# Second-layer statistics taken from the evacuation's sums and from ScalarE's squares, in a two-layer convolution kernel

## The chip, the cores and the metric

One Trainium2 chip, one core of it. The time is that of the device for one execution, in microseconds (us), and the median of several executions is taken. Engines: PE (TensorE, matmuls), DVE (VectorE), ACT (ScalarE), POOL (GpSimd), SP (SyncE, which issues the DMAs).

## The reference

The input x is 16 images of 32 channels and 256x256 points in float32. Two layers follow each other, each with a normalisation ahead and a residual:

```python
# layer 0: diff conv (x, dh, dw features) + spectral conv, on the group-normalised x
x = x + _L0_conv_ref(_gn(x), L0_conv_conv_w, L0_conv_conv_b, L0_conv_w1r, ...)
# layer 1: 3x3 convolution with padding 1, on the group-normalised result
x = x + _L1_conv_ref(_gn(x), L1_conv_weight, L1_conv_bias)
```

`_gn` has 16 groups of two channels: it subtracts the mean over (2 channels, 256, 256) and divides by the root of the variance plus 1e-5. So layer 1 of an image can start only when the mean and the variance of that image's layer-0 result are known. In layer 0, `dw` is the difference to the right neighbour, and it is zero in the last column.

## The kernel before

The kernel has a first part (spectra and mixing of modes) that ends at about 980 us, a short setup, and the part `images`, which takes the rest and which the change touches. `images` goes through the 16 images b in order. The 128 partitions are 4 rows (j) by 32 channels. An image is 16 chunks k of 16 rows, that is 128x1024 elements (4 row groups of 256 points) each.

For each chunk and layer the work is:

- ACT, `produce(a, b, k)`: an Identity activation of the chunk with per-partition scale and bias into `hn` (float32; two buffers), then a cast into the high half of a ring `win[a]` (float16). In layer 0 a second, 4-element activation doubles the last column, as column 256 of `hn`, so that the difference there is zero.
- POOL, `low(a, b, k)`: `hn` minus the high half, into the low half of `win[a]`. ACT may produce chunk n + 2 only when POOL is done with chunk n.
- DVE, `skew(a, b, k)`: two or three copies on 64 partitions from `win` into the ring `mid`, shifted by a row group.
- PE, `layer0` or `layer1`: two half-chunks p = 2k and 2k + 1 of matmuls out of `win` and `mid` into three pairs of PSUM banks. The second half of chunk k needs chunk k + 1 skewed. The 4-chunk ring lets ACT produce chunk k when the convolution of chunk k - 4 is done.
- DVE, `evacuate(a, b, k)`: residual plus scaled PSUM, in place (`freed` is signalled).
- DVE, `row_statistics(b, k)`, in layer 0 only: two `bn_stats` on the chunk.

The queues are written out by hand. PE does layer 0 of b from half-chunk 6 on, then half-chunks 0 and 1 of layer 0 of b + 1, then two small matmuls `mean(b, 0)` and `mean(b, 1)`, which sum over the group's partitions, then half-chunks 2 to 5 of b + 1, then layer 1 of b. Between chunks of layer 1, PE also does the inverse transforms (`invert`) of image b + 2, which ACT casts and DVE subtracts.

DVE at the end of layer 0 does, in `statistics`: `bn_aggr` of 32 records, the mean for PE, the skew of chunk 2 of b + 1, the variance for PE, then `meanwhile` (the evacuation of chunk 0 of b + 1 and the skew of its chunk 3), and then, once ACT has taken the root, eight small operations that give `sc1`, the scale and bias of layer 1. ACT waits for `sc1` and produces layer 1. The chunks 0 to 2 of b + 1 have their `row_statistics` during layer 1 of b. Chunks 0 to 3 of an image lie in `xe` (two buffers), the others in `x1`.

The last image (b = 15) has no image behind it. The images 2 to 13 run in a loop of two images a turn. In the setup, SP issues 28 small loads of weights and constants while POOL clears `win` and `mid`.

## Time and profile before

| what | us |
|---|---|
| median of 3 runs | 3449.05 (3448.94 to 3452.0) |
| profiled execution, own time | 3458.96 |
| its span, first to last instruction | 3457.1 |
| PE busy | 2802.7 (81%) |
| DVE busy | 2978.5 (86%) |
| ACT busy | 2132.8 (62%) |
| POOL busy | 1658.8 (48%) |

The durations in the rows below are those of the profiled execution, which took 9.9 us more than the median; a sum made from them is made against its own time. Busy shares are averages over all stages of the kernel.

### The profile page before, as it was taken

The numbers are of one execution on the slowest core, as the hardware profiler recorded it, in microseconds if no ns is written. First come the engines' busy times: TensorE is split into PE (matmuls) and PEld (weight loads), VectorE is DVE, ScalarE is ACT, GpSimd is POOL, SyncE is SP. The second block draws the span as 40 slices with busy tenths as digits, with TensorE's granted clock in tenths as the row PEclk, the third lists the DMA queues.
The fourth block names the chain that finished last, engine by engine and source line by source line (L and its number), as shares of the span: only waits on it lengthen the run. The fifth ranks groups of instructions, "written<-read, shape, count | busy, mean of one in ns | idle before, by whom it ended". The sixth has DMA issues, their size and how long they took to land.

```text
span 3457.1 us, 100457 instructions
## 1 busy us (share of the span) xinstructions
PE 2802.7 (81%) x40520; PEld 1792.0 (52%) x40520; DVE 2978.5 (86%) x5744; ACT 2132.8 (62%) x2593; POOL 1658.8 (48%) x648
## 2 busy tenths in 40 slices
PE   3777767762328999999988999998999999899997
PEld 3766666752213546455454545545454554546555
DVE  7999999954459999999899899989889998989885
ACT  5888888867736555565555556555555655556544
POOL 4777777750034444444444444444444444444544
PEclk9877777675558999999999999999999999999998
DMA  6666666627754356373544627264462736447254
GB/s 199 202 200 200 198 204 197 208 68 131 142 87 86 88 117 155 62 186 70 140 109 95 164 55 186 68 140 111 93 164 56 186 69 137 111 93 172 63 136 99
DMA packets 491724, 453.34 MB, mean 131 GB/s; under 512 B 45141, under 2 KB 488917, under 8 KB 491222
## 3 DMA queue, kind: packets, MB, share of 16 engines
q1 hardware_dynamic: 491222, 446.36, 52.8%
q8 instruction: 349, 5.72, 0.7%
q14 instruction: 153, 1.25, 0.1%
HBM read 294.73 MB, written 142.61 MB: 127 GB/s over the span
## 4 chain that ended last, share of the span: by engine, by line
issue 28%; POOL 24%; DVE 9%; PE 8%; ACT 1%; POOLq 0%; DVEq 0%; ACTq 0%
POOL im_win L877 24%; PE ps L1162 5%; DVE im_mid L1006 4%; DVE im_x L991 2%; DVE im_bs L998 1%; PE ps L1143 1%; PE ps L1135 1%; DVE im_gi L977 1%; PE ps L1127 1%; PE ps L1178 1%; DVE im_xe L991 0%; POOLq L876 0%; ACT im_win L922 0%; ACT im_hn L919 0%; ACT im_gi L929 0%
## 5 line engine op out<-in xcount | busy, mean ns | idle before, releaser
L877 POOL TENSOR_TENSOR im_win<-im_hn,im_win 128x1028 f16<-128x1028 f32 (+1 forms) x512 | 1108.4, 2167 | 1319.5 <-ACT im_win L922 1315.2
L1162 PE MATMUL ps<-im_mid,im_lw 128*32 128x512 f16 x9792 | 1042.0, 370 | 103.6 <-DVE im_mid L1006 93.0
L1006 DVE COPY im_mid<-im_win 64x2080 f16<-64x2080 f16 (+2 forms) x1152 | 1019.2, 894 | 26.0 <-POOL im_win L877 17.9
L1162 PE MATMUL ps<-im_win,im_lw 128*32 128x512 f16 x9216 | 1035.8, 383 | 0.0
L1162 PEld LDWEIGHTS ps<-im_mid,im_lw 128*32 128x32 f16 x9792 | 674.2, 96 | 458.4 <-DVE im_mid L1006 121.7
L259 POOL TENSOR_TENSOR sp_lo<-sp_xt,sp_hi 128x2048 f16<-128x2048 f32 x128 | 522.2, 4080 | 225.2 <-DVE sp_hi L412 182.6
L922 ACT CAST im_win<-im_hn 128x1028 f16<-128x1028 f32 (+1 forms) x512 | 536.9, 1049 | 16.3
L991 DVE SCALAR_TENSOR_TENSOR im_x<-ps,im_q,im_x 128x1024 f32<-128x1024 f32 x384 | 492.8, 1283 | 41.7 <-PE ps L1162 30.3
L913 ACT ACTIVATE im_hn<-im_x,im_scc 128x1024 f32<-128x1024 f32 x192 | 238.5, 1242 | 357.6 <-PE ps L1143 333.1
L1162 PEld LDWEIGHTS ps<-im_win,im_lw 128*32 128x32 f16 x9216 | 455.2, 97 | 2.3
L1143 PE MATMUL ps<-im_win,im_lw 128*64 128x512 f16 x1536 | 443.1, 398 | 9.2 <-DVE im_mid L1006 9.2
L1143 PE MATMUL ps<-im_mid,im_lw 128*64 128x512 f16 (+1 forms) x1728 | 444.8, 372 | 0.0
L1135 PE MATMUL ps<-im_win,im_lwr 128*128 128x512 f16 x1536 | 435.7, 394 | 0.2 <-POOL im_win L877 0.2
L919 ACT ACTIVATE im_hn<-im_x,im_sc 128x1024 f32<-128x1024 f32 x192 | 238.8, 1244 | 213.9 <-PE ps L1162 213.9
L1127 PE MATMUL ps<-im_iw,im_gi 128*128 128x256 f16 x2048 | 328.4, 285 | 29.3 <-issue 23.2
L340 DVE BATCH_NORM_STATS2 sp_st<-sp_xt 128x6 f32<-128x512 f32 x512 | 336.0, 679 | 8.9 <-DMA sp_xt<-in_x_dram 8.9
L475 PE MATMUL ps_y<-sp_th,sp_hi 128*128 128x66 f16 x4096 | 302.9, 221 | 21.7 <-issue 12.9
L475 PEld LDWEIGHTS ps_y<-sp_th,sp_hi 128*128 128x128 f16 x4096 | 304.8, 124 | 23.0 <-issue 13.6
L278 ACT ACTIVATE sp_xt<-sp_xt,sp_sn 128x1024 f32<-128x1024 f32 x256 | 305.1, 1254 | 0.0
L475 PE MATMUL ps_y<-sp_th,sp_lo 128*128 128x66 f16 x2048 | 295.3, 222 | 0.0
L1127 PEld LDWEIGHTS ps<-im_iw,im_gi 128*128 128x128 f16 x2048 | 166.0, 101 | 244.6 <-issue 166.4
L991 DVE SCALAR_TENSOR_TENSOR im_xe<-ps,im_q,im_xe 128x1024 f32<-128x1024 f32 x128 | 164.2, 1283 | 135.4 <-PE ps L1143 108.5
(128 smaller groups left out, 3641.6 us busy)
## 6 DMA issues: line engine op xcount, KB each, us to landing
sp_xt<-in_x_dram SPq DMA_DIRECT2D x128, 1024.0 KB, 6.0
im_x<-in_x_dram SPq DMA_DIRECT2D x384, 256.0 KB, 5.0
out_dram<-im_x SPq DMA_DIRECT2D x384, 256.0 KB, 4.8
im_xe<-in_x_dram SPq DMA_DIRECT2D x128, 256.0 KB, 4.8
out_dram<-im_xe SPq DMA_DIRECT2D x128, 256.0 KB, 4.0
modes<-sp_xi SPq DMA_DIRECT2D x256, 32.0 KB, 4.2
modes_scratch<-mx_g SPq DMA_DIRECT2D x16, 512.0 KB, 8.5
im_gm<-modes_scratch SPq DMA_DIRECT2D x32, 256.0 KB, 6.1
```

The costliest lines, as they stand in the source:

```text
L259: nc.gpsimd.tensor_tensor(lo[q % 2][:], xt[q][:], hi[q % NHI][:], ALU.subtract).then_inc(lo_out, 1)
L278: last = nc.scalar.activation(v, v, ACT.Identity, bias=sn[:, 1, q, g:g + 1], scale=sn[:, 0, q, g:g + 1])
L340: ins = nc.vector.bn_stats(st[:, c, :], xt[q][:, c].rearrange("p a w -> p (a w)"))
L475: last = nc.tensor.matmul(o, part[:, c, hh, wh * P:(wh + 1) * P], th[:, hl, hh, :], start=(k == 0), stop=(k == 5))
L877: nc.gpsimd.tensor_tensor(win[a][:, 1, g0:g0 + GC, X0:X0 + W + 1 - a], hn[h][:, :, 0:W + 1 - a], win[a][:, 0, g0:g0 + GC, X0:X0 + W + 1 - ...
L922: nc.scalar.copy(win[a][:, 0, g0:g0 + GC, X0:X0 + wd], hn[h][:, :, 0:wd]).then_inc(hi_out, 1)
L991: nc.vector.scalar_tensor_tensor(out=at, in0=ps[:, bank:bank + 2, :].rearrange("p a w -> p (a w)"), scalar=q[:, a:a + 1], in1=at, op0=ALU. ...
L1006: last = nc.vector.tensor_copy(to, of)
L1127: nc.tensor.matmul(ps[:, bank, W * i:W * (i + 1)], gi[par][:, r:r + J, :].rearrange("p h o -> p (h o)"), iw[:, hl, :], start=(i == hl == 0 ...
L1135: nc.tensor.matmul(ps[:, bank, W * at:W * (at + count)], lwr[:, wl].rearrange("p m o -> p (m o)"), rhs, start=False, stop=False, skip_grou ...
L1143: last = nc.tensor.matmul(ps[64 * half:64 * half + 64, bank, W * at:W * (at + count)], lw0[:, wl, half].rearrange("p m o -> p (m o)"), rhs ...
L1162: last = nc.tensor.matmul(ps[32 * j:32 * j + 32, bank, W * at:W * (at + count)], lw1[:, wl, j, dx, :], rhs, start=(dx == wl == xl == at == 0),
```

## The change

- `row_statistics` (bn_stats) and `bn_aggr` go. The evacuation of layer 0 gets an accumulating output that gives each chunk's sum per partition (`ssum`).
- ACT gets `squares(b, k)`: a Square activation of the evacuated chunk, with the first layer's scale and a bias that centres it, into a scratch tile, whose accumulating output gives each chunk's sum of squares (`ssq`).
- DVE's `statistics` works out mean and variance from `ssum` and `ssq` by small operations; the rest of it is as before.
- ACT's 4-element activation for the last column goes; POOL copies the last column of both halves of `win[0]` after its subtract, behind a wait on that subtract.
- Places of the squares on ACT: chunk k - 4 behind `produce(0, b, k)`; chunk 15 ahead of `produce(0, b + 1, 3)`; chunks 0 to 2 of b + 1 in layer 1 of b behind k = 4, 5, 6; for the first image all three ahead of `produce(0, 0, 4)`.
- Setup: 4 more small loads (`ncb`), one more DVE operation; `scales` on ACT gets a second small operation per image.

```diff
-                nc.gpsimd.tensor_tensor(win[a][:, 1, g0:g0 + GC, X0:X0 + W + 1 - a], hn[h][:, :, 0:W + 1 - a],
-                                        win[a][:, 0, g0:g0 + GC, X0:X0 + W + 1 - a], ALU.subtract
-                                        ).then_inc(lo_out, 1)
+                nc.gpsimd.tensor_tensor(win[a][:, 1, g0:g0 + GC, X0:X0 + W], hn[h][:],
+                                        win[a][:, 0, g0:g0 + GC, X0:X0 + W], ALU.subtract
+                                        ).then_inc(lo_out if a else edge, 1)
+                if a == 0:
+
+                    pool.wait_ge(edge, NC * b + k + 1)
+                    pool.sem_inc(stepped_p, 1)
+                    nc.gpsimd.tensor_copy(win[0][:, :, g0:g0 + GC, X0 + W:X0 + W + 1],
+                                          win[0][:, :, g0:g0 + GC, X0 + W - 1:X0 + W]).then_inc(lo_out, 1)
...
-                    nc.scalar.activation(hn[h][:, :, 0:W], src, ACT.Identity, bias=t, scale=s).then_inc(h_out[0], 1)
-
-                    nc.scalar.activation(hn[h][:, :, W:W + 1], src[:, :, W - 1:W], ACT.Identity,
-                                         bias=t, scale=s).then_inc(h_out[0], 1)
-                    act.wait_ge(h_out[0], 2 * (NC * b + k) + 2)
+                    nc.scalar.activation(hn[h][:], src, ACT.Identity, bias=scc[par][:, 1:2], scale=scc[par][:, 0:1]
+                                         ).then_inc(h_out[0], 1)
...
+            def squares(b, k, par):
+                wait(act, sq_out, NC * b + k)
+                act.wait_ge(freed, unit(0, b, k)[0] + 1)
+                nc.scalar.activation(junk[:], place(par, k), ACT.Square, bias=scc[par][:, 2:3], scale=scc[par][:, 0:1],
+                                     accum_out=ssq[:, k:k + 1]).then_inc(sq_out, 1)
...
             def body(b, par, more, inverts):
                 for k in range(EC + RING - 1, NC):
                     produce(0, b, k, par)
+                    squares(b, k - RING, par)
                 if more:
                     scales(b + 1, 1 - par)
-                    for k in range(EC):
+                for k in range(EC - 1):
+                    if more:
                         produce(0, b + 1, k, 1 - par)
+                    squares(b, k + NC - RING, par)
+                squares(b, NC - 1, par)
+                if more:
+                    produce(0, b + 1, EC - 1, 1 - par)
                 act.wait_ge(mean_out, 2 * b + 2)
...
                 for k in range(NC):
                     produce(1, b, k, par)
+                    if more and EC <= k < 2 * EC - 1:
+                        squares(b + 1, k - EC, 1 - par)
...
-                    in1=at, op0=ALU.mult, op1=ALU.add).then_inc(freed, 1)
-
-            def row_statistics(b, k, par):
-                dve.wait_ge(freed, unit(0, b, k)[0] + 1)
-                for h in range(2):
-                    last = nc.vector.bn_stats(bs[:, 2 * k + h, :],
-                                              place(par, k)[:, 2 * h:2 * h + 2].rearrange("p g w -> p (g w)"))
-                last.then_inc(bn_out, 1)
+                    in1=at, op0=ALU.mult, op1=ALU.add, accum_out=None if a else ssum[:, k:k + 1]).then_inc(freed, 1)
...
-                nc.vector.tensor_copy(pad[:], bs[:, 0, 0:1])
-                nc.vector.bn_aggr(mv[:], bs[:].rearrange("p n s -> p (n s)")).then_inc(own, 1)
+                n = 1.0 / (2 * NC * 512)
+                dve.wait_ge(freed, unit(0, b, NC - 1)[0] + 1)
+
+                nc.vector.tensor_reduce(sums[:, 0:1], ssum[:], AX_X, ALU.add).then_inc(own, 1)
+                nc.vector.reciprocal(ris[:], scc[par][:, 0:1]).then_inc(own, 1)
                 dve.wait_ge(own, m + 1)
+                nc.vector.tensor_scalar(mv[:, 0:1], sums[:, 0:1], n, None, ALU.mult).then_inc(own, 1)
+                dve.wait_ge(own, m + 3)
                 nc.vector.tensor_tensor(mc[:], mv[:, 0:1], b3p[:], ALU.subtract).then_inc(mean_in, 1)
+                nc.vector.tensor_scalar(mh[:], mv[:, 0:1], scc[par][:, 0:1], scc[par][:, 2:3], ALU.mult, ALU.add
+                                        ).then_inc(own, 1)
+                dve.wait_ge(sq_out, NC * b + NC)
+                nc.vector.tensor_reduce(sums[:, 1:2], ssq[:], AX_X, ALU.add).then_inc(own, 1)
+                dve.wait_ge(own, m + 4)
+                nc.vector.tensor_scalar(mh[:], mh[:], mh[:, 0:1], None, ALU.mult).then_inc(own, 1)
+                dve.wait_ge(own, m + 6)
+                nc.vector.scalar_tensor_tensor(out=vh[:], in0=sums[:, 1:2], scalar=n, in1=mh[:], op0=ALU.mult,
+                                               op1=ALU.subtract).then_inc(own, 1)
+                dve.wait_ge(own, m + 7)
+                nc.vector.tensor_scalar(mv[:, 1:2], vh[:], ris[:, 0:1], ris[:, 0:1], ALU.mult, ALU.mult).then_inc(own, 1)
...
+                    sp.dma_start(ncb[s], cb.rearrange("(c u) -> c u", u=1)).then_inc(loaded, 16)
```

## Rows read from the trace of the kernel before

**Rows 1.** Windows: stretch, us; busy of PE, PEld, DVE, ACT, POOL; granted clock, DMA

```profile
1982.00:2034.00 52.00, 50.51 (x343) 22.68 (x341) 50.97 (x69) 33.10 (x40) 27.29 (x13) 1.00 0.47 92
2034.00:2056.00 22.00, 15.52 (x140) 7.02 (x144) 17.64 (x28) 9.57 (x10) 9.54 (x4) 0.84 0.01 1
2056.00:2112.00 56.00, 55.84 (x1051) 38.49 (x1047) 53.93 (x54) 35.90 (x34) 25.13 (x12) 1.00 0.61 142
```

**Rows 2.** Timeline of PE, layer 0: first and last of 24 half-chunk starts

```profile
1985.22 0.61 PE L1127 MATMUL ps<-im_iw,im_gi 128*128 128x256 f16 x4
...
2030.47 0.61 PE L1127 MATMUL ps<-im_iw,im_gi 128*128 128x256 f16 x4
```

**Rows 3.** Timelines of ACT and DVE, one chunk of layer 0

```profile
2001.16 1.24 ACT L913 ACTIVATE im_hn<-im_x,im_scc 128x1024 f32<-128x1024 f32 x1 [1.41 <-PE ps L1143]
...
2002.72 1.05 ACT L922 CAST im_win<-im_hn 128x1028 f16<-128x1028 f32 x1
...
2003.38 1.28 DVE L991 SCALAR_TENSOR_TENSOR im_x<-ps,im_q,im_x 128x1024 f32<-128x1024 f32 x1
...
2005.90 1.46 DVE L1006 COPY im_mid<-im_win 64x2080 f16<-64x2080 f16 x3
```

**Rows 4.** Groups of instructions by form: count, busy us, mean ns, idle before

```profile
L998 DVE BATCH_NORM_STATS2 im_bs<-im_x 128x6 f32<-128x512 f32 x384 | 247.0, 685 | 6.7
...
L915 ACT ACTIVATE im_hn<-im_x,im_scc 128x4 f32<-128x4 f32 x192 | 72.8, 379 | 0.0
...
L1015 DVE BATCH_NORM_AGGREGATE im_mv<-im_bs 128x2 f32<-128x192 f32 x16 | 16.2, 1011 | 0.0
...
L1267 POOL MEMSET im_mid<- 128x8320 f16 x2 | 14.0, 7046 | 0.0
...
L1362 POOL MEMSET const-float32-0.0<- 128x1 f32 x1 | 0.1, 98 | 0.3 <-issue 0.3
```

**Rows 5.** Timelines of ACT and PE at an image's boundary, in order of time

```profile
2028.67 1.25 ACT L913 ACTIVATE im_hn<-im_xe,im_scc 128x1024 f32<-128x1024 f32 x1 [1.38 <-PE ps L1143]
...
2035.07 0.59 PE L1185 MATMUL ps_s<-im_mc,mats 128*128 128x1 f32 x2 [2.56 <-DVE im_mc L1017]
...
2036.85 0.59 PE L1185 MATMUL ps_s<-im_vv,mats 128*128 128x1 f32 x2 [1.20 <-DVE im_vv L1024]
...
2040.85 1.24 ACT L919 ACTIVATE im_hn<-im_xe,im_sc 128x1024 f32<-128x1024 f32 x1 [3.11 <-DVE im_sc L1042]
2042.12 1.04 ACT L922 CAST im_win<-im_hn 128x1024 f16<-128x1024 f32 x1
...
2048.58 0.39 PE L1162 MATMUL ps<-im_mid,im_lw 128*32 128x512 f16 x1 [1.38 <-DVE im_mid L1006]
...
2053.56 0.39 PE L1162 MATMUL ps<-im_mid,im_lw 128*32 128x512 f16 x1 [2.84 <-DVE im_mid L1006]
```

**Rows 6.** Timeline of DVE at the same boundary

```profile
2031.12 1.27 DVE L991 SCALAR_TENSOR_TENSOR im_x<-ps,im_q,im_x 128x1024 f32<-128x1024 f32 x1
...
2037.91 1.47 DVE L1006 COPY im_mid<-im_win 64x2080 f16<-64x2080 f16 x3
2039.41 0.16 DVE L1029 TENSOR_SCALAR im_hv<-ps_s 128x1 f32<-128x1 f32 x1
```

**Rows 7.** Timelines of SP and DVE in the setup, of PE in the first image

```profile
984.69 0.64 SPq L1254 DMA_DIRECT2D im_b3p<-in_L_conv_bias_dram  x1
...
1003.23 6.54 DVE L1302 COPY su_t<-su_c 128x64 f32<-128x64 f32 x1
...
1080.35 0.64 PE L1143 MATMUL ps<-im_win,im_lw 128*64 128x512 f16 x1 [6.27 <-DVE im_mid L1006]
```

**Rows 8.** Timelines of DVE, POOL and PE at the end of layer 1

```profile
2113.07 5.08 DVE L1006 COPY im_mid<-im_win 64x2080 f16<-64x2080 f16 x3
...
2113.30 2.34 POOL L877 TENSOR_TENSOR im_win<-im_hn,im_win 128x1028 f16<-128x1028 f32 x1 [0.44 <-ACT im_win L922]
...
2118.21 0.39 PE L1162 MATMUL ps<-im_mid,im_lw 128*32 128x512 f16 x1 [1.99 <-DVE im_mid L1006]
```

More of the change, by code:

```diff
@@ L934, in scales @@
             def scales(b, par):
-                nc.scalar.copy(scc[par][:], sc0[:, b, :] if isinstance(b, int) else
+                nc.scalar.copy(scc[par][:, 0:2], sc0[:, b, :] if isinstance(b, int) else
                                sc0[:, bass.ds(b, 1), :].rearrange("p u t -> p (u t)")).then_inc(scc_out, 1)
-                act.wait_ge(scc_out, b + 1)
+                act.wait_ge(scc_out, 2 * b + 1)
+                nc.scalar.activation(scc[par][:, 2:3], scc[par][:, 0:1], ACT.Identity, bias=scc[par][:, 1:2],
+                                     scale=ncb[:, 0:1]).then_inc(scc_out, 1)
+                act.wait_ge(scc_out, 2 * b + 2)
             def body(b, par, more, inverts):
@@ L963, in _ @@
                 invert(1, i, 1)
+            for k in range(EC - 1):
+                squares(0, k, 0)
             for k in range(EC, EC + RING - 1):
```

58 lines of the change are left out of this document (30 added, 28 removed).

## The prediction

> **What bounds the kernel now.** I read the page first: DVE is busy 86% of the span and PE 81%, ACT 62%, POOL 48%. An average over stages does not say which of the two ends last, so I cut one image out of the steady part of the last kernel stage by windows [rows 1]. In the layer-0 stretch (1982 to 2034) PE is busy 50.5 of 52 us and DVE 51.0; in layer 1 (2056 to 2112) PE is busy 55.8 of 56. Between them lies a boundary of 22 us in which PE is busy only 15.5 us, at a mean granted clock of 0.84. The reader is to see that a change of DVE's load can pay only where PE stands still.
>
> Is PE in layer 0 held by DVE? The timeline of PE says no [rows 2]: the 24 half-chunks between the two rows shown start 1.967 us apart, (2030.47 - 1985.22)/23, with no wait between them, 3.93 us a chunk. DVE needs the same [rows 3]: the evacuation starts at 2003.38, two bn_stats lie between (0.685 us each, [rows 4]), and the skew ends at 2005.90 + 1.46 = 2007.36, 3.98 us after. So DVE follows PE with no gap and falls a little behind; freeing it leaves PE's 3.93 us as they are. The 21.9 us of bn_stats per image (32 x 0.685) are not the gain.
>
> The place where DVE does hold PE is the boundary [rows 5, 6]. ACT shows when the last convolution of layer 0 is done: it was waiting for it and starts at 2028.67; call that T, about 2028.6. DVE, behind, evacuates the same chunk only at 2031.12. Then come bn_stats, bn_aggr, the two mean matmuls (PE waits 2.56 and 1.20 us), a skew, and the normalisation, ready for ACT at 2040.85 = T + 12.25. From there ACT, POOL and DVE make the first rows of layer 1, and PE, which has meanwhile done four half-chunks of the next image, waits 1.38 and then 2.84 us. What starts layer 1 is the moment at which ACT gets its scale; the two mean waits lie ahead of a wait that is there anyway.
>
> **The change, part by part.** (1) bn_stats leaves DVE: no wait of PE goes in the stages, but the backlog of 2.5 us at T goes, since evacuation and skew alone are 1.28 + 1.46 = 2.7 us of 3.93.
> (2) The evacuation of layer 0 also gives sums. No row shows an accumulating DVE instruction. Bounds: 0, and a second pass over the chunk, 1.28 us [rows 3]; nearer lies one more small operation, 0.16 us as the one at 2039.41 [rows 6]; I take 0.1. It matters only after T, since DVE now has 1.2 us to spare per chunk. The Trainium skill, "VectorE: DVE Perf Modes", section "Two Vector instructions with no wait between them", says that an operation which also writes its accumulator is two instructions; by it the small operation is there in full, and the sum 15 x 0.06 = 0.9 us worse.
> (3) ACT loses the 4-element column operation (0.379 us, [rows 4]; 0.29 us of start-to-start time, since a cast starts 1.27 us after its activation where there is none [rows 5] and 1.56 us where there is one [rows 3]) and gains a Square of 128x1024, 1.24 us like the Identity of that shape, plus an accumulator read c of 0 to 0.38 us, the latter as the column operation; I take 0.25. ACT now waits 1.41 us per layer-0 chunk for PE [rows 3]; after, a chunk is 1.27 + 1.05 + 1.24 + 0.25 = 3.8 us of 3.93 at most, less what neighbours overlap. It still hides behind PE; without that cover (c above 0.37, or 0.55 with an overlap of 0.1 at two seams) it would cost 13 chunks times the excess per image.
> (4) POOL copies the last column after its subtract, behind a wait on itself. Bounds: 0.1 us (the one-element memset, [rows 4]) and 2.1 us (POOL's subtract of a whole chunk); eight elements are nearest to the memset, and with the waits I take p = 0.3. In layer 0 POOL is busy 27.3 of 52 us in 13 subtracts [rows 1], 2.1 us each, with 1.9 us idle per chunk. What is queued behind the wait is only the next subtract.
> (5) The statistics chain: out go the copy and bn_aggr (1.01 us, [rows 4]), in come two reduces of 16 elements, a reciprocal and five scalar operations at some 0.16 us each, about 0.6 us behind the evacuation for the mean and 0.65 us behind the last square for the variance.
> (6) The last square is put ahead of the next image's chunk 3 on ACT. That chunk now waits for it, and DVE's skew of chunk 3 stands ahead of the normalisation in DVE's queue. This is what is late next.
>
> The new boundary, from T: evacuation to T+1.45; Square and read to T+2.9; ACT activation and cast of chunk 3 to T+5.2; POOL 2.1 and p, to T+7.7; DVE skew of three copies 1.47 (as the row of 2037.91 [rows 6]) to T+9.2; the normalisation and hand-over, 1.45 us as before (2039.4 to 2040.85), to T+10.65. The other branch is shorter: variance at T+3.6, skew 2 to T+5.1, second mean asked for at T+5.5 (before T+8.2), next evacuation to T+6.9. So the gain is 12.25 - 10.65 = 1.6 us at each of 15 boundaries, 24 us. The last image has no next chunk; there the chain goes from bn_stats 1.29, copy and bn_aggr 1.1 to a Square with read 1.5 and small operations, 0.9 us less.
>
> Once each: ACT does three squares ahead of chunk 4 of the first image, and PE is waiting for just that chunk's skew, 6.27 us until 1080.35 [rows 7]: 3 x 1.4 = 4.2 us lost. Setup gets four small loads on SP, 0.64 us to issue each as its neighbour of the same shape [rows 7], and one DVE link. They delay DVE's first step by 2.5 us, but DVE stands there behind POOL's memsets in any case: its copy of 128x64 takes 6.54 us [rows 7] beside memsets of 7.0 us [rows 4]. I count 0.6 us; without the cover 2.7.
>
> Sum: -24.0 - 0.9 + 4.2 + 0.6 = -20.1 us on the profiled execution's own 3458.96 us (span 3457.1), which stood 9.9 above the median. On the median: 3449 - 20 = 3429, say 3430.
>
> **Ports.** At the end of layer 1 [rows 8] DVE's skew of the last chunk, three copies which alone take 1.47 us, lasts 5.08 us because POOL's subtracts lie between them (one takes 2.34 us instead of 2.1), and PE waits 1.99 us until 2118.21. Now POOL's subtract may start 0.29 us earlier, at 2113.01 instead of 2113.30, and the first copy starts at 2113.07: a tie. If POOL wins, each copy stands behind it and PE starts 0.6 to 2.3 us later; if DVE wins, the small copy takes a turn that a subtract had, and PE starts up to 1.5 us earlier. I put 0 in the sum and keep both ends.
> The Trainium skill, "SBUF — State Buffer", section "Who interferes with whom", says that a DVE copy in a two-port mode and GpSimd lock each other out for a whole instruction, by order of issue; by it the tie goes to POOL, and the worse end holds. The trace agrees, with a subtract and copies that lengthen each other.
>
> **The rivals.** A, the clock (other side). PE's short waits go and one of 4.5 us stands ahead of layer 1 (T+14, four half-chunks after the second mean, to T+18.4, 1.6 us ahead of today's 2048.58). In the boundary now, 0.16 x 22 = 3.5 us of full clock are lost, so some 7 us pass at 1.2 GHz; most fall on half-chunks with a wait behind them, which costs nothing. If they move behind the start of layer 1, the 2.9 us wait there hides some, and 4 us at half speed cost 2.0 us per boundary: 15 x (2.0 - 1.6) + 3.9 = +10, 3459. It decides from 1.35 us lost per boundary, (24 - 3.9)/15. For it: a wait in one piece as long as this is not there today. Against: with the 2.56 us wait goes what stands ahead of today's low level.
> B, the ports fall to POOL each time: 15 x (2.3 - 1.6) + 3.9 = +14, 3463; decides from the same 1.35 us. Against: only a hair decides and DVE is queued there already.
> C, the ports fall to DVE, and the last wait of layer 1 shrinks by 1.5 us: 22 us more, 3408.
> D, the change shortens nothing: c and p (or a slower evacuation, which counts once in the chain) together are 1.3 us above what I took. Then 15 x 0.3 cancels against the start: 3449; at p's far bound 3456. For it: these are unseen prices on the one chain that matters. Against: small operations on the three engines took 0.1 to 0.4 us.
>
> **How the numbers follow.** Forecast 0.46, with its own range 3422 to 3440 (c and the accumulator at 0 and at a small operation, and p 0.2 us off, move 15 x 0.5 us). A 0.15, B 0.08, C 0.12, D 0.19. About 0.2%, 7 us, is what a measurement tells from no change. Faster by more: forecast, C and a little of D, 0.60; within: most of D and the near side of A, 0.22; slower: A and B, 0.18. The range 3408 to 3460 holds the forecast, D and A, reaches to C, and leaves out B and what lies past C, somewhat under 0.2.
>
> **What would show it.** In the profile after: the last evacuation starts 0.05 us after PE's end; PE's waits for the means fall from 2.56 and 1.20 us to none and about 1; ACT's first activation of layer 1 starts at T + 10.7; the wait of PE ahead of layer 1 grows to 4 or 5 us; half-chunks of layer 0 stay at 1.967 us; ACT's Square is about 1.24 us with a small read behind it. I am wrong if ACT's chunk exceeds 3.93 us, if the POOL copy takes a microsecond, if the granted clock is low inside layer 1, or if the skew at its end takes more than 5.1 us.

## The result and the profile after

The changed kernel takes 3408.1 us (3404.3 to 3415.0) against 3450.5 us for the kernel before beside it: a ratio of 0.987, with an interval of 0.9851 to 0.9889. That is 42 us less, twice the 20 us of the forecast, and the time of rival C. A second measurement of the same kernel on another chip gave 0.9871 (0.9849 to 0.9893). The profiled execution took 3415.01 us (span 3413.1) against 3458.96, 44.0 us less; the rows below are of that one.

**The end of layer 1** answers to [rows 8]. Timelines of DVE and POOL in the changed kernel; the columns are start, duration, engine and line, and in brackets the wait ahead of it:

```profile
2099.54 3.13 DVE L1027 COPY im_mid<-im_win 64x2080 f16<-64x2080 f16 x3
2102.70 1.28 DVE L1019 SCALAR_TENSOR_TENSOR im_x<-ps,im_q,im_x 128x1024 f32<-128x1024 f32 x1
...
2099.48 2.54 POOL L885 TENSOR_TENSOR im_win<-im_hn,im_win 128x1024 f16<-128x1024 f32 x1 [0.23 <-ACT im_win L931]
2102.19 0.33 POOL L892 COPY im_win<-im_win 128x8 f16<-128x8 f16 x1 [0.17 <-POOL im_win L885]
2102.46 2.06 POOL L885 TENSOR_TENSOR im_win<-im_hn,im_win 128x1024 f16<-128x1024 f32 x1
```

The three copies take 3.13 us instead of 5.08, because POOL's small copy (0.33 us) and the wait for it stand where the next subtract stood; DVE's third copy gets in between: it starts at 2102.36, ahead of the next subtract at 2102.46, and takes 0.31 us, where before it took 2.16 us beside the second subtract. POOL is first here, by 0.06 us (2099.48 and 2099.54), and that did no harm. PE no longer waits here. Before, 14 images lost 1.99 us each at this place and one more 0.49 us, 28 us together. The groups of PE's waits over the whole kernel (us in total, times, longest), first of before, then of after, hold these 28 us among the 38.8 by which the waits for `mid` in layer 1 fall; the second mean's wait, 19.7 us before, has grown:

```profile
PE ps L1162 <- DVE im_mid L1006: 93.0, 52, 9.3
```

```profile
PE ps L1193 <- DVE im_mid L1027: 54.2, 23, 9.1
PE ps_s L1216 <- DVE im_vv L1059: 52.1, 16, 4.8
```

**The boundary** answers to [rows 5, 6]. It is best read from the start of the next image's first half-chunk, 2028.51 before and 2014.97 after (T lies 0.1 us behind it). Kernel before, PE:

```profile
2028.51 0.61 PE L1127 MATMUL ps<-im_iw,im_gi 128*128 128x256 f16 x4
```

Changed kernel, DVE, POOL, ACT, PE:

```profile
2013.78 1.87 DVE L1013 TENSOR_TENSOR im_gm<-im_gm,im_dc 1x32 f32<-1x32 f32 x1
2015.58 1.26 DVE L1019 SCALAR_TENSOR_TENSOR im_x<-ps,im_q,im_x 128x1024 f32<-128x1024 f32 x1
...
2018.98 1.40 DVE L1027 COPY im_mid<-im_win 64x2080 f16<-64x2080 f16 x2
...
2020.60 1.91 DVE L1059 SCALAR_TENSOR_TENSOR im_vv<-im_dm,im_mv 128x1 f32<-128x1 f32 x1
...
2023.64 1.47 DVE L1027 COPY im_mid<-im_win 64x2080 f16<-64x2080 f16 x3
...
2013.54 2.07 POOL L885 TENSOR_TENSOR im_win<-im_hn,im_win 128x1024 f16<-128x1024 f32 x1 [1.55 <-ACT im_win L931]
...
2020.50 2.00 POOL L885 TENSOR_TENSOR im_win<-im_hn,im_win 128x1024 f16<-128x1024 f32 x1 [4.51 <-ACT im_win L931]
2022.67 0.22 POOL L892 COPY im_win<-im_win 128x8 f16<-128x8 f16 x1 [0.17 <-POOL im_win L885]
...
2018.12 1.23 ACT L925 ACTIVATE im_hn<-im_xe,im_scc 128x1024 f32<-128x1024 f32 x1
...
2026.57 1.24 ACT L928 ACTIVATE im_hn<-im_xe,im_sc 128x1024 f32<-128x1024 f32 x1 [3.12 <-DVE im_sc L1077]
...
2014.97 0.61 PE L1158 MATMUL ps<-im_iw,im_gi 128*128 128x256 f16 x4
...
2018.90 0.38 PE L1216 MATMUL ps_s<-im_mc,mats 128*128 128x1 f32 x2
...
2022.57 0.58 PE L1216 MATMUL ps_s<-im_vv,mats 128*128 128x1 f32 x2 [3.29 <-DVE im_vv L1059]
...
2034.16 0.39 PE L1193 MATMUL ps<-im_mid,im_lw 128*32 128x512 f16 x1 [0.65 <-DVE im_mid L1027]
...
2038.99 0.61 PE L1193 MATMUL ps<-im_mid,im_lw 128*32 128x512 f16 x1 [2.69 <-DVE im_mid L1027]
```

ACT's first activation of layer 1 comes 11.60 us after that half-chunk's start, 12.34 before: 0.74 us gained, not 1.6. Two tiny DVE operations have grown, while a subtract of POOL runs beside each: L1013 takes 1.87 us (0.18 before) and L1059 1.91 us (0.22 before, where no subtract lay beside it). From the second mean to layer 1's second half-chunk it is 16.42 us, 16.71 before.

**Layer 0 and layer 1** answer to [rows 1]. Windows of the changed kernel (busy of PE, PEld, DVE, ACT, POOL; granted clock, DMA):

```profile
1976.00:2012.00 36.00, 36.00 (x246) 16.30 (x243) 24.05 (x39) 32.76 (x39) 21.02 (x20) 1.00 0.39 75
2012.00:2040.00 28.00, 21.38 (x154) 9.28 (x156) 23.74 (x44) 15.46 (x17) 13.68 (x8) 0.86 0.01 1
2040.00:2098.00 58.00, 58.00 (x1079) 44.80 (x1071) 49.58 (x48) 39.38 (x39) 23.80 (x12) 0.98 0.59 137
```

PE is busy throughout this stretch of layer 0 at a granted clock of 1.00, with DVE at 24 of 36 us where it had 51 of 52, and the half-chunks still start 1.967 us apart. DVE's relief of nearly a third bought nothing there. The new operations by form:

```profile
L936 ACT ACTIVATE im_junk<-im_x,im_scc 128x1024 f16<-128x1024 f32 x192 | 237.6, 1238 | 48.4 <-DVE im_x L1019 48.3
L936 ACT ACTIVATION_READ_ACCUMULATOR im_junk<-im_x,im_scc 128x1 f32 x192 | 35.8, 186 | 0.0
L1019 DVE DVE_READ_ACCUMULATOR im_x<-ps,im_q,im_x 128x1 f32 x192 | 15.6, 81 | 0.0
L892 POOL COPY im_win<-im_win 128x8 f16<-128x8 f16 x256 | 69.4, 271 | 42.7 <-POOL im_win L885 42.7
L1059 DVE SCALAR_TENSOR_TENSOR im_vv<-im_dm,im_mv 128x1 f32<-128x1 f32 x16 | 29.0, 1810 | 0.6
```

**The first image** answers to [rows 7]: PE waits for the skew of chunk 4 as forecast, 4.0 us longer than the 6.27 of before.

```profile
1080.04 0.64 PE L1174 MATMUL ps<-im_win,im_lw 128*64 128x512 f16 x1 [10.23 <-DVE im_mid L1027]
```

### The profile page after: what moved, and what is told of

The parts are those of the page before. It is cut to its first block, busy times and chain, and to the rows that moved or that the text cites. A ratio compares the mean times of both kernels' runs of the same rounds, so it can differ in the third digit from the quotient of the medians.

```text
span 3413.1 us, 101389 instructions
## 1 busy us (share of the span) xinstructions
PE 2791.7 (82%) x40520; PEld 1876.8 (55%) x40520; DVE 2642.6 (77%) x5585; ACT 2381.2 (70%) x2865; POOL 1702.3 (50%) x904
## 4 chain that ended last, share of the span: by engine, by line
issue 25%; POOL 24%; PE 14%; DVE 4%; ACT 1%; POOLq 1%; ACTq 0%
POOL im_win L885 23%; PE ps L1193 8%; DVE im_mid L1027 3%; PE ps L1174 2%; PE ps L1166 2%; PE ps L1158 1%; POOL im_win L892 1%; PE ps L1209 1%; DVE im_x L1019 1%; POOLq L884 0%; DVE im_xe L1019 0%; ACT im_gi L944 0%; ACT im_win L931 0%; DVE im_vv L1059 0%; POOLq L890 0%
## 5 line engine op out<-in xcount | busy, mean ns | idle before, releaser
L885 POOL TENSOR_TENSOR im_win<-im_hn,im_win 128x1024 f16<-128x1024 f32 x512 | 1084.7, 2120 | 1190.4 <-ACT im_win L931 1190.1
L1027 DVE COPY im_mid<-im_win 64x2080 f16<-64x2080 f16 (+2 forms) x1152 | 959.7, 842 | 54.1 <-POOL im_win L885 40.6
L1193 PEld LDWEIGHTS ps<-im_mid,im_lw 128*32 128x32 f16 x9792 | 743.8, 97 | 349.7 <-DVE im_mid L1027 73.7
L931 ACT CAST im_win<-im_hn 128x1024 f16<-128x1024 f32 x512 | 535.5, 1046 | 16.2
L1158 PE MATMUL ps<-im_iw,im_gi 128*128 128x256 f16 x2048 | 325.2, 283 | 33.7 <-issue 27.6
```

Of the source, the lines that this page charges most:

```text
L885: nc.gpsimd.tensor_tensor(win[a][:, 1, g0:g0 + GC, X0:X0 + W], hn[h][:], win[a][:, 0, g0:g0 + GC, X0:X0 + W], ALU.subtract).then_inc(lo_ou ...
L931: nc.scalar.copy(win[a][:, 0, g0:g0 + GC, X0:X0 + W], hn[h][:]).then_inc(hi_out, 1)
L1027: last = nc.vector.tensor_copy(to, of)
L1158: nc.tensor.matmul(ps[:, bank, W * i:W * (i + 1)], gi[par][:, r:r + J, :].rearrange("p h o -> p (h o)"), iw[:, hl, :], start=(i == hl == 0 ...
L1193: last = nc.tensor.matmul(ps[32 * j:32 * j + 32, bank, W * at:W * (at + count)], lw1[:, wl, j, dx, :], rhs, start=(dx == wl == xl == at == 0),
```

## The experiments

Every ratio is to the kernel before on the same chip. Three more columns come from the timeline of PE in each kernel's profiled execution. "Image" is the usual time from one image's first mean matmul to the next one's in the loop, of those without a low stretch and without the wait of 4 to 6 us that PE has at each turn of the loop. A "low stretch" is TensorE at the lower of its two levels behind the start of layer 1: at least 13 of the short matmuls in a row at about 0.6 us instead of 0.38. It is counted over 15 images. Where it costs something, an image takes about 1.7 us more (before: 148.53 against 146.86 us). Not every one does: a short one can end in the wait for the second half-chunk, which then merely shrinks. "Costly" counts those after which the first 200 short matmuls end more than 0.8 us later, from the second mean on, than in the best image of the same kernel.

| kernel | ratio | interval | image, us | low stretches | costly |
|---|---|---|---|---|---|
| before | 1 | | 146.9 | 6 | 6 |
| changed | 0.9870, 0.9871 | 0.9849 to 0.9893 | 143.4 | 7, 5 | 5, 4 |
| statistics only | 0.9994, 0.9994 | 0.9982 to 1.0007 | 144.6 to 146.6, nearly all low | 15, 14 | 9, 14 |
| column only | 0.9873 | 0.9852 to 0.9895 | 144.0 | 6 | 6 |
| column only, rows apart | 0.9945 | 0.9933 to 0.9958 | 144.7 | 9 | 9 |
| turn only | 0.9956 | 0.9941 to 0.9972 | 145.0 | 12 | 12 |
| no column | 0.9987 | 0.9977 to 0.9996 | 146.6 | 4 | 4 |
| no column, rows tight | 0.9984 | 0.9974 to 0.9994 | 145.8 | 9 | 9 |
| changed, rows apart | 0.9913 | 0.9899 to 0.9926 | 144.0 | 8 | 7 |

### Which half of the change carries the gain

The statistics alone: the changed kernel with the column part taken back, the rows of `hn` with it (in part):

```diff
-        hn = [sb(f"hn{i}", [P, GC, W], F32) for i in range(2)]
+        hn = [sb(f"hn{i}", [P, GC, W + 1], F32) for i in range(2)]
...
-                    nc.gpsimd.tensor_copy(win[0][:, :, g0:g0 + GC, X0 + W:X0 + W + 1],
-                                          win[0][:, :, g0:g0 + GC, X0 + W - 1:X0 + W]).then_inc(lo_out, 1)
...
+                    nc.scalar.activation(hn[h][:, :, W:W + 1], src[:, :, W - 1:W], ACT.Identity,
+                                         bias=t, scale=s).then_inc(h_out[0], 1)
```

> The changed kernel with the last column's double back on ScalarE (and one subtract per chunk on GpSimd), so only the statistics are changed. Theory 1 (the wait at the end of layer 1 went because GpSimd's small copy takes the turn between DVE's copies that a subtract had before): the three copies there take about 5 us again, PE waits about 2 us at each image's end, and the time is some 30 us above the changed kernel, about 3436 (only the boundary's 0.75 to 1 us per image is left as gain). Rival 2 (it went because DVE has no bn_stats any more or because ACT's and DVE's work stands elsewhere in time): the wait stays away and the time is within 8 us of the changed kernel, 3408 to 3416. Rival 3 (ACT becomes the bound in layer 0, its chunk 0.29 us longer): half-chunks of layer 0 over 1.967 us and the time above 3450; against it, ACT still waits 0.38 us per chunk in the changed kernel.

Measured: 0.9994, that is 2 us with an interval across zero. The wait at the end of layer 1 is back at 1.97 us. Timelines of DVE and POOL in this kernel, as the ones of before:

```profile
2112.23 5.08 DVE L1026 COPY im_mid<-im_win 64x2080 f16<-64x2080 f16 x3
...
2112.45 2.35 POOL L885 TENSOR_TENSOR im_win<-im_hn,im_win 128x1028 f16<-128x1028 f32 x1 [0.43 <-ACT im_win L930]
2114.97 2.19 POOL L885 TENSOR_TENSOR im_win<-im_hn,im_win 128x1028 f16<-128x1028 f32 x1 [0.16 <-ACT im_win L930]
```

So rival 2 falls. But theory 1 had also left 0.75 to 1 us per image, 11 to 15 us, for the boundary, and these aren't in the median either. Its profiled execution took 3440.7 us, the median 3454.6, so it was measured again.

> The kernel with the statistics alone once more: its profiled execution took 3440.7 us, the others up to 3458 with a median of 3454.6, so that its profile may not show what the statistics do in most executions. Theory (what the shorter boundary gains, TensorE loses again at its lower level behind the start of layer 1): a median ratio of 0.999 again, and a profile with a long low stretch (36 to 42 of the short matmuls at about 0.6 us) in most images. Rival (there is a gain of 15 us that the first measurement missed): ratio 0.995 or 0.996.

Measured: 0.9994 again, the profiled execution this time 3454.74 us. Timelines of PE, DVE, POOL and ACT at a boundary, and windows ahead of and behind layer 1's start:

```profile
2030.70 0.61 PE L1157 MATMUL ps<-im_iw,im_gi 128*128 128x256 f16 x4
...
2036.13 0.38 PE L1215 MATMUL ps_s<-im_vv,mats 128*128 128x1 f32 x2 [1.11 <-DVE im_vv L1058]
...
2048.83 0.61 PE L1192 MATMUL ps<-im_mid,im_lw 128*32 128x512 f16 x1 [4.53 <-DVE im_mid L1026]
...
2053.81 0.61 PE L1192 MATMUL ps<-im_mid,im_lw 128*32 128x512 f16 x1 [0.95 <-DVE im_mid L1026]
...
2035.86 0.22 DVE L1058 SCALAR_TENSOR_TENSOR im_vv<-im_dm,im_mv 128x1 f32<-128x1 f32 x1
...
2036.06 2.07 POOL L885 TENSOR_TENSOR im_win<-im_hn,im_win 128x1028 f16<-128x1028 f32 x1 [4.12 <-ACT im_win L930]
...
2041.10 1.24 ACT L927 ACTIVATE im_hn<-im_xe,im_sc 128x1024 f32<-128x1024 f32 x1 [4.29 <-DVE im_sc L1076]
```

```profile
2036.00:2044.40 8.40, 8.16 (x54) 3.65 (x54) 5.39 (x17) 3.53 (x4) 2.98 (x2) 1.00 0.01 3
2048.83:2057.60 8.77, 7.82 (x72) 2.63 (x76) 6.30 (x6) 1.72 (x2) 4.37 (x2) 0.50 0.01 2
```

For comparison the kernel before, the same two places:

```profile
2036.80:2045.00 8.20, 8.15 (x41) 3.52 (x41) 5.20 (x14) 4.35 (x5) 1.76 (x1) 0.71 0.01 2
...
2053.56:2062.00 8.44, 8.44 (x156) 4.75 (x160) 7.56 (x11) 4.58 (x4) 2.21 (x1) 1.00 0.01 2
```

Before, the lower level falls on the four half-chunks ahead of layer 1 (clock 0.71), where PE would otherwise only wait, and layer 1 runs at 1.00. With the statistics alone these four run at 1.00, PE then waits 4.53 us in one piece, and the first 8.8 us of layer 1 run at 0.50. That is the forecast's rival A, down to the wait of 4.5 us. In the second profile 14 of 15 images have such a long stretch, in the first 8, with 7 short ones; that goes with their 14 us of difference.

The boundary itself is shorter here than in any estimate. ACT's first activation of layer 1 comes 10.40 us after the half-chunk's start (2041.10 - 2030.70), 12.34 before and 11.60 in the changed kernel: 1.94 us gained, 29 us over 15 images. Neither of the two tiny operations is blocked; L1058 starts 0.20 us ahead of POOL's subtract and takes 0.22 us, while in the changed kernel it starts 0.10 us behind the subtract's start and takes 1.91. The clock takes 19 of them back, with 14 costly stretches of some 2.1 us each instead of 6 of 1.7, and the first image's squares 4. Of the 6 us that this leaves, 1 to 2 were measured.

The other half, the kernel before with the column moved (the diff of POOL and ACT ahead, and nothing of the statistics):

> The kernel before with only the last column's double moved to GpSimd; statistics by bn_stats as before. Theory 1 (GpSimd's small copy takes the turn): the wait of 1.99 us at the end of layer 1 goes, at 15 or 16 images, some 30 us: 3420. Rival 2 (the lighter DVE or the statistics did it): PE still waits about 2 us there and the time is 3443 to 3450; what ScalarE loses, 0.29 us per chunk, hides behind PE.

Measured: 0.9873. The whole gain of the change, to within the interval, comes with its smaller part, the one without the statistics. The wait at the end of layer 1 is gone, as theory 1 has it, but the gain is 44 us and not 30: so there is something else in the column part. Its diff holds a third thing beside the copy and ACT's operation, the rows of `hn`, to which the next section comes.

### What in the column part does it

One short instruction on POOL, nothing taken off ACT (in part):

```diff
+        turn = sb("turn", [P, 1], F32)
...
+                if a == 0:
+                    pool.wait_ge(lo_out, n + 1)
+                    pool.sem_inc(stepped_p, 1)
+                    nc.gpsimd.tensor_copy(turn[:], eps[:])
```

> The kernel before, with one added instruction and its wait: behind each of layer 0's subtracts GpSimd waits for the subtract and copies one element into a scratch tile that nobody reads. ScalarE's column operation stays. Theory 1 in its narrow form (what counts is that something short stands between two subtracts, so that a DVE copy gets in sooner): the wait at the end of layer 1 shrinks by 1.5 us or more, 3420 to 3428. Rival (what counts is that ScalarE's chunk is ready 0.29 us earlier once the column operation is gone): no gain, 3447 to 3455.

Measured: 0.9956, 15 us of gain from adding an instruction whose result nobody reads. Timelines of POOL and DVE in this kernel:

```profile
2111.27 0.30 POOL L885 COPY im_turn<-im_eps 128x1 f32<-128x1 f32 x1 [0.17 <-POOL im_win L879]
2111.53 2.15 POOL L879 TENSOR_TENSOR im_win<-im_hn,im_win 128x1028 f16<-128x1028 f32 x1
...
2108.53 3.20 DVE L1012 COPY im_mid<-im_win 64x2080 f16<-64x2080 f16 x3
```

The three copies take 3.20 us, the wait of PE is gone in every image, and an image without a low stretch takes 1.9 us less. The mechanism is as stated, and the size of 20 to 30 us isn't reached: there are 12 low stretches now instead of 6, and 15 x 1.9 - 6 x 1.7 = 18 us, near the 15 measured.

The opposite, ACT's operation left out and no turn given (in part; the kernel gets the last column wrong):

```diff
-                    nc.scalar.activation(hn[h][:, :, W:W + 1], src[:, :, W - 1:W], ACT.Identity,
-                                         bias=t, scale=s).then_inc(h_out[0], 1)
```

> The kernel before, with the last column's double left out altogether: ScalarE's 4-element operation goes, cast and GpSimd's subtract cover 256 columns of each row as in layer 1, and the column of the window keeps the zero of the start, so every image's last column is computed from a wrong neighbour. This is ScalarE's relief without GpSimd's small copy. Theory (the wait of PE at the end of layer 1 goes by the copy's turn alone): that wait stays at about 2 us, and what is left is the 0.28 us from the second mean to the second half-chunk of layer 1 and up to 0.6 us elsewhere, 4 to 13 us in all: 3437 to 3446. Rival (the relief is the whole of it, ScalarE being earlier everywhere): 3405 to 3415 and no wait.

Measured: 0.9987, 4.5 us. The wait stays at 1.97 us. ACT's relief is small, 0.3 us per image, and the 16.71 us from the second mean to the second half-chunk, whose loss of 0.29 us I had put down to it, stay too.

What was left is the tile's shape. The diff changes `hn` from rows of W + 1 to rows of W elements, which the list of the change above doesn't name. The changed kernel with that alone taken back:

```diff
-        hn = [sb(f"hn{i}", [P, GC, W], F32) for i in range(2)]
+        hn = [sb(f"hn{i}", [P, GC, W + 1], F32)[:, :, 0:W] for i in range(2)]
```

> The changed kernel, with the rows of ScalarE's intermediate tile one element further apart, as they were in the kernel before; nothing else. Theory: GpSimd's subtract takes 2.08 us again instead of 2.00, on no path of PE in the stages and once per boundary: 0.08 x 15 = 1 us more than the changed kernel, not to be told from it. Rival: the contiguous rows are part of the gain at the end of layer 1 (a tie that 0.08 us decides), then PE waits there again and the time is 20 us or more above the changed kernel.

Measured: 0.9913, 15 us slower than the changed kernel, with an interval (0.9899 to 0.9926) clear of that one's. Neither theory said this. PE doesn't wait at the end of layer 1, so the rival's mechanism is wrong, and 1 us was wrong as a size. The trace has the rest: POOL's subtract alone takes 2.08 us with rows apart and 2.00 without, and layer 1 begins with four of them in series, with copies of DVE between. Kernel before, then changed kernel, POOL at the start of layer 1:

```profile
2043.24 2.07 POOL L877 TENSOR_TENSOR im_win<-im_hn,im_win 128x1024 f16<-128x1024 f32 x1 [9.82 <-ACT im_win L922]
2045.47 7.48 POOL L877 TENSOR_TENSOR im_win<-im_hn,im_win 128x1024 f16<-128x1024 f32 x3 [0.16 <-ACT im_win L922]
```

```profile
2028.97 2.00 POOL L885 TENSOR_TENSOR im_win<-im_hn,im_win 128x1024 f16<-128x1024 f32 x1 [6.08 <-ACT im_win L931]
2031.19 7.19 POOL L885 TENSOR_TENSOR im_win<-im_hn,im_win 128x1024 f16<-128x1024 f32 x3 [0.22 <-ACT im_win L931]
```

Three subtracts take 7.19 instead of 7.48 us, which is the 0.29 us between 16.42 and 16.71, and they stand on the path that starts layer 1's second half-chunk. The kernel with rows apart alone taken back has the times of before again (9.71 us for the four, 16.7 us). With rows tight an image is 0.6 us shorter in all, 9 us over the 15, and there are 2 or 3 costly stretches fewer, 3 to 5 us.

> The kernel before with the last column's double on GpSimd, and the rows of the intermediate tile left 257 elements apart: the column part without its contiguous rows. Theory (turn and rows add up): the ratio is that of the column part plus what the rows cost in the changed kernel, 0.9873 + 0.0042 = 0.9915; the subtract takes 2.08 us, the wait at the end of layer 1 is gone, 16.71 us from the second mean to layer 1's second half-chunk. Rival (the rows matter only beside the new statistics): 0.987 to 0.989.

Measured: 0.9945, lower in gain than the 0.9915 of the theory. The rows matter without the new statistics as well (0.9945 against 0.9873, 25 us), so the rival falls. They are worth 0.7 us per image (144.7 and 144.0), 10 us, and 9 low stretches have become 6, 5 us; 10 us of the 25 are left unplaced.

> The kernel before with the last column's double left out altogether (that column of the window keeps its zero, as in the kernel without it that measured 0.9987) and the rows of the intermediate tile contiguous, 256 instead of 257 elements apart. Theory (contiguous rows shorten each of GpSimd's subtracts from 2.08 to 2.00 us, and four of them stand one behind the other ahead of layer 1's second half-chunk): 0.29 us per image from the second mean to that half-chunk, 16.42 instead of 16.71, and a little at the mean: 4 to 10 us, ratio 0.996 to 0.998; the wait of 1.97 us at the end of layer 1 stays. Rival (the rows decide the order of the engines at the end of layer 1, and the copy's turn is only a help): that wait goes too, ratio 0.990 or less.

Measured: 0.9984, where the kernel without contiguous rows had 0.9987. The 16.41 us are there and an image takes 0.8 us less (145.8 against 146.6), but there are 9 low stretches instead of 4: 15 x 0.8 - 5 x 1.7 = 4 us, of which 1 was measured. The wait at the end of layer 1 stays, 1.8 us. So only the turn removes it. As ratios the three parts give less than the whole: 0.9956 for the turn, 0.9987 for ACT's relief and 0.9984 / 0.9987 = 0.9997 for the rows come to 0.994, and the column part has 0.9873. As times of an image without a low stretch they add up: 1.9, 0.3 and 0.8 us off 146.9 make 143.9, where column only has 144.0, and without the rows 144.7. A good part of the 23 us between the two sums lies in the costly stretches: the turn alone has 12 where column only has 6, which is 10 us; the rest isn't placed.

### What holds the boundary

> The changed kernel itself, so that the kernels that edit it have it beside them on one chip. Expected as before: a ratio of 0.987, some 44 us less than the kernel before.

Measured: 0.9871. Then single edits to it.

```diff
-                nc.vector.scalar_tensor_tensor(out=vv[:], in0=dm[:], scalar=dm[:, 0:1], in1=mv[:, 1:2],
-                                               op0=ALU.mult, op1=ALU.add).then_inc(mean_in, 1)
+                nc.vector.tensor_scalar(vv[:], dm[:], dm[:, 0:1], mv[:, 1:2], ALU.mult, ALU.add).then_inc(mean_in, 1)
```

> The changed kernel, with the variance's last operation on DVE written as a tensor_scalar, whose only tensor input is one column, instead of a scalar_tensor_tensor with two. Theory (DVE's operation of 1.91 us, against 0.22 us in the kernel before, was held up by GpSimd's subtract beside it): the operation takes about 0.2 us, the second mean's wait of PE falls from 3.29 to about 1.6 us, and layer 1 starts up to 0.75 us earlier (the skew of chunk 3 was held from 2022.89, when GpSimd's copy was done, to 2023.64), 15 x 0.75 = 11 us less than the changed kernel. Rival (the skew of chunk 3 then meets something else, or the low level of the clock moves into layer 1, 1.7 us in each image where it does): within 5 us of the changed kernel.

Measured: 0.9863 (0.984 to 0.9886), not to be told from the changed kernel. The block is gone: the operation takes 0.27 us, though it again starts 0.10 us behind the start of a subtract (2011.75). Timelines of DVE and PE, and the windows of layer 1's start:

```profile
2011.85 0.27 DVE L1059 TENSOR_SCALAR im_vv<-im_dm,im_mv 128x1 f32<-128x1 f32 x1
...
2012.17 0.38 PE L1215 MATMUL ps_s<-im_vv,mats 128*128 128x1 f32 x2 [1.65 <-DVE im_vv L1059]
...
2024.72 0.39 PE L1192 MATMUL ps<-im_mid,im_lw 128*32 128x512 f16 x1 [4.38 <-DVE im_mid L1027]
```

```profile
2024.70:2029.50 4.80, 3.25 (x36) 1.14 (x36) 4.78 (x4) 1.74 (x2) 4.21 (x2) 0.59 0.00 0
```

From the first mean to layer 1's start it is 14.58 us (2010.14 to 2024.72), 15.26 in the changed kernel (2018.90 to 2034.16): 0.68 of the expected 0.75 us. But PE's wait there is again one piece, of 4.38 us, the first 4.8 us of layer 1 run at a mean clock of 0.59, and 14 images have a low stretch instead of 5 or 7. Only 5 of the 14 are costly: the others end in the wait for the second half-chunk, and such an image takes 142.7 us, 0.7 less than in the changed kernel. So the profiled execution, 3401.95 us against 3408.38, is 6 of the expected 11 us shorter, which is the theory's side. The three other executions took 3407 to 3409 us, and by the median 3 us remain; that the clock takes the rest, as the rival has it, isn't shown by this trace. The trace agrees with the Trainium skill, page "SBUF — State Buffer", section "Who interferes with whom", by which a DVE instruction with two inputs in SBUF contends with a GpSimd instruction that reads SBUF, and one with at most one such input, outside the two-port modes, doesn't: 1.91 us beside the subtract with two, 0.27 us with one.

The last square behind the next image's chunk 3:

```diff
-                squares(b, NC - 1, par)
                 if more:
                     produce(0, b + 1, EC - 1, 1 - par)
+                squares(b, NC - 1, par)
```

> The changed kernel, with ScalarE's square of the last chunk behind the next image's chunk 3 instead of ahead of it. If the prediction's chain (last square, then chunk 3 on ScalarE, GpSimd, DVE's skew, normalisation) sets the start of layer 1, chunk 3 comes 1.4 us or more earlier while the square, which waits for DVE's evacuation in any case, comes little later: 0.5 to 1 us less per boundary, 3393 to 3401. If instead the second mean behind the variance sets it (DVE's operation for the variance ended only 1.9 us after it could have), nothing is gained, 3404 to 3415, or the later square costs up to 1 us each, 3423.

Measured: 0.9861 (0.9838 to 0.9884), nothing that can be told. Chunk 3 starts on ACT 0.16 us after the half-chunk's start (2014.02 and 2013.86) instead of 3.15 us. An image without a costly stretch takes 142.5 us, 0.9 less than in the changed kernel, so the shorter chain does pay where the clock holds; 7 of 14 low stretches are costly, and they take part of it back.

The constant mode two chunks earlier:

```diff
-                    if inverts and k == NC - 2:
+                    if inverts and k == NC - 4:
```

> The changed kernel, with DVE's 32-element subtraction of the constant mode done two chunks earlier in layer 0, so that it does not stand ahead of the last chunk's evacuation. In the changed kernel it took 1.87 us beside GpSimd's subtract, and the evacuation began at 2015.58, where PE's end would have allowed about 0.5 us less. Only one image in two has it. Theory: 0.5 us or a little less per such boundary, 7 x 0.5 = 3 to 4 us less than the changed kernel, which can hardly be told from it; the operation takes 0.2 or up to 1.9 us wherever a subtract of GpSimd lies beside it. Rival (chunk 12 has less room): no gain or a loss of up to 5 us.

Measured: 0.9859 (0.9835 to 0.9882), 12 low stretches, of which 5 are costly. The operation takes 0.18 us at its new place, and the first to the second mean 3.20 us instead of 3.67. It was blocked in 13 images and not in one of two, as expected above, so 13 x 0.5 = 6 us were to be had. 4 us were measured, within the noise.

> The changed kernel with three edits together: the last square behind the next image's chunk 3, the variance's last operation with one tensor input, the constant mode two chunks earlier. Theory (the boundary's chain is the last evacuation, chunk 3 or the second mean, then the normalisation): each takes its part of one chain, together 1 to 2 us per boundary below the changed kernel, 3380 to 3395 if the kernel before measures 3450. Rival (what is won ahead of layer 1 is lost again by TensorE's lower level behind its start, as in the kernel with the statistics alone): 0 to 10 us below the changed kernel.

Measured: 0.9853 (0.9828 to 0.9878), with a low stretch in all 15 images, 9 of them costly. That is 6 us below the changed kernel: the rival's result. An image without a costly stretch takes 142.4 us, 1.0 less than in the changed kernel, 15 us; 9 costly stretches instead of 4 take some 8 us back.

The first image's squares behind the three chunks that PE waits for:

```diff
-            for k in range(EC - 1):
-                squares(0, k, 0)
             for k in range(EC, EC + RING - 1):
                 produce(0, 0, k, 0)
+            for k in range(EC - 1):
+                squares(0, k, 0)
```

> The changed kernel, with ScalarE's three squares of the first image's chunks 0 to 2 behind its chunks 4 and following instead of ahead of them. If the loss of the first image is what the prediction says (3 x 1.4 = 4.2 us, PE waiting 10.23 us instead of 6.27 for a skew), that wait falls to about 6.3 us and the kernel gains 4 us, ratio 0.9860 where the changed kernel has 0.9871. If the squares only move the wait to a later chunk, PE waits there and nothing is gained.

Measured: 0.984 (0.9825 to 0.9854). The wait is back at 6.27 us:

```profile
1074.55 0.63 PE L1174 MATMUL ps<-im_win,im_lw 128*64 128x512 f16 x1 [6.27 <-DVE im_mid L1027]
```

The 4 us are there; 10 us against the changed kernel's ratio is more than that, with intervals that overlap. There are 3 low stretches in this profile instead of 5 or 7, which is some 2 to 3 us more.

> The changed kernel with the two edits that leave TensorE's waits ahead of layer 1 as they are or nearly: the first image's squares late (0.9840) and the constant mode two chunks earlier (0.9859 alone, against 0.9871). Expected: 0.983, as the four edits together (0.9837); if the constant mode's gain is given back behind the start of layer 1, 0.984.

Measured: 0.9831 (0.9816 to 0.9846), median 3397.3 us, the fastest kernel of the study. Of 12 low stretches 4 are costly, and an image without one takes 142.9 us.

> All four edits to the changed kernel together: the last square behind chunk 3, the variance's last operation with one tensor input, the constant mode two chunks earlier, the first image's squares late. Expected from the single ones (0.9861, 0.9863, 0.9859, and 4 us for the last; the three together 0.9853): 0.984 to 0.985, if the first image's 4 us are of their own kind, since TensorE's lower level behind the start of layer 1 does not come into them.

Measured: 0.9837 (0.9823 to 0.985), 3401.0 us, not to be told from the two edits' 0.9831. Its images are shorter where the clock holds, 142.5 us against 142.9, 6 us in all, but it has 9 costly stretches against 4, some 7 us. So the two edits that shorten the boundary further bring nothing more here.

## Why the prediction was wrong

The sign was right and the forecast, 3430, was 22 us too high: 20 us of gain were forecast and 42 measured. The measured 3408 lies on the lower end of the range. It is also rival C's figure, and that is luck: C had 22 us at the end of layer 1, where 28 were won by another way than the tie, and it neither had the 13 us missing at the boundary nor what the rows of `hn` bring.

**The step that failed** is "Ports. At the end of layer 1", where "I put 0 in the sum". It was worth 1.99 us in each of 14 images and 0.49 in one, 28 us, and not by the tie that I described (who is first at 2113.0). With ACT's operation gone and no small copy, the wait stays at 1.97 or 1.8 us; with the small copy alone it goes. The forecast named the cause in half a sentence ("the small copy takes a turn that a subtract had"), and then hung it on the tie, although the turn is there whoever goes first: in the changed kernel POOL was first by 0.06 us, which the forecast took for the worse end, and with the turn alone DVE was first (2108.53), and PE's wait is gone in both. The row of 2113.07 showed three copies lengthened by two subtracts: a second subtract that comes later by a short instruction and a wait lets the third copy in, which takes 0.3 us then. Rival C had the price low (1.5) and the chance low (0.12). Two more terms missed, and they are in steps (4) and (5) below: the rows of `hn`, put at nothing, and the boundary, 24 us forecast and 11 measured.

Step by step:

- (1) "no wait of PE goes in the stages": right. Half-chunks stay at 1.967 us with DVE at 24 of 36 us. That the backlog of 2.5 us goes is right in the main: the last evacuation starts 0.5 us after T instead of 0.05 us after PE's end, held by L1013.
- (2) The accumulator of DVE costs a second instruction of 0.081 us, 0.1 was taken.
- (3) ACT's Square took 1.238 us, its read 0.186 (c was 0.25), and a chunk still hides behind PE.
- (4) POOL's small copy takes 0.22 us alone and its wait on itself 0.17: 0.39 where p was 0.3. Missed in this step: the rows of `hn` become contiguous in the same diff. It was priced at nothing, since I took "2.1 us each" for every subtract, before and after. In the changed kernel it carries 15 us, and 25 us in column only.
- (5) and (6), the chain from T: square and read ended at T + 3.1 (forecast 2.9), chunk 3's cast at T + 5.35 (5.2), POOL's copy at T + 7.83 (7.7). Then the skew should have started and did so 0.75 us late, because L1059 (0.22 us before) stood for 1.91 us beside POOL's subtract, and DVE's next evacuation behind it. The normalisation followed at T + 11.5 instead of 10.65. So the "1.6 us at each of 15 boundaries, 24 us" measured 15 x 0.74 = 11 us. PE's waits for the means, forecast as none and about 1 us, became none and 3.29. The marks up to POOL's copy were within 0.35 us. So what failed in this term is not the chain but the price of two small operations on DVE, which were taken as short and not as ones that a subtract beside them can hold up. With the statistics alone, where neither is blocked, the boundary gains 1.94 us, more than the 1.6 forecast.
- The first image: 4.2 forecast, 3.96 measured (10.23 - 6.27), and 4 us came back when the squares were moved.

In one sum for the profiled execution: -28 at the end of layer 1, -11 at the boundary, -4 for 0.29 us at layer 1's start, +4 in the first image, that is -39 of the -44.0 us measured; the other 5 us aren't placed. It is a sum of differences in the trace, and more than 5 us stay open in it, since PE's waits at the turns of the loop are 4.4 us longer in this execution than in that of before (27.6 and 23.2 us), for a reason that the profile doesn't show. The share of the statistics in it is not the 11 us of the boundary: column only shows 12.34 to 11.97 there by itself. An image takes 143.4 us with them and 144.0 without, 9 us over the 15, of which the first image costs 4; taken away (column only, 0.9873) the statistics leave the measured time where it is.

**Rival A** was given 0.15 for the whole change. It isn't what the changed kernel as a whole met, and still the mechanism of most runs: it swallows most of what the statistics alone gain at the boundary, and a third to a half of the turn's gain and of the three boundary edits' together. In the changed kernel the blocked variance keeps PE waiting 3.29 us for the second mean, the lower level then falls on the four half-chunks that are waited out anyway, and only 7 and 5 images have a low stretch in layer 1, 5 and 4 of them costly. That the one comes from the other is read from their order in time, not tested. What decides whether a given image has one isn't settled: neighbouring images of one execution differ.

## What to carry to other kernels

When two engines lengthen each other's instructions, ask of each edit whose turn comes after whose: one short instruction in a queue can be worth more than the work that the change takes away. Price every line of a diff, a tile's shape too, at the place where the instructions that read it stand in series. And what is won ahead of a stretch where an engine waits anyway may come back as a longer wait in one piece and a lower clock behind it, so a shorter chain counts only when the next stage's clock is read as well.

## What the runs showed of the hardware

- A POOL subtract of 128x1024 takes 2.00 us with contiguous rows of 256 elements in its fp32 input and 2.08 us with rows 257 apart.
- A DVE operation on a single column, 0.22 us alone, took 1.91 us with two tensor inputs when it started 0.10 us behind the start of such a subtract (1.81 us is the mean over 16, one of them unblocked), and 0.22 us when it started 0.20 us ahead of one. With one tensor input and a pointer scalar it took 0.27 us, 0.10 us behind a subtract's start.
- An accumulating output cost a second instruction: 0.081 us on DVE and 0.186 us on ACT, each behind a pass over 128x1024.
- In this kernel the low level came with a long wait of TensorE, but not at one fixed moment: after 4.53 us without work the next matmuls ran at 0.61 us at once, for 8.8 us; after 4.38 us they started at 0.39 us and went to 0.63 some 0.9 us later. After 0.65 us they started at 0.39 us, and in some images fell to 0.61 behind the next wait of 2.69 us.
